# Second graph layer: one tile of gathered rows in 32 moved from GpSimd to SyncE and ScalarE

## The chip, the cores and the metric

One core of one Trainium2 chip runs the whole program. The metric is the device time of one execution in microseconds (us), the median of several. TensorE (PE in the profile), VectorE (DVE), ScalarE (ACT), GpSimd (POOL) and SyncE (SP) each take their own instructions in order. SyncE and ScalarE start transfers on queues of their own (`DMA_DIRECT2D` in the profile); GpSimd starts the indirect ones, whose row numbers lie in SBUF (`DMA_INDIRECT`).

## What is computed

Two graph layers over 12,500 nodes with 48 features and 412,500 edges, each with a residual sum and a layer norm. The change lies in the second layer, which is, cut to what matters:

```
h1  = relu(einsum('ni,rij->nrj', x, weight1) + bias1)     # 8 relations
h2  = einsum('nrj,rjo->nro', h1, weight2)
msg = h2[src, rel_type] * norm                            # one row of 48 floats for each edge
agg = segment_sum(msg, dst, num_segments=12500)
x   = layernorm(x + relu(agg + bias2))
```

The edges come sorted by `dst`.

## The kernel before

The program is a sequence of blocks, and all five engines meet between one block and the next. The first layer's edges, its sums and the node products that write `h2` to HBM come first. `layer1_edges` then does the gather and the segment sum of the second layer, and `layer1_nodes` the rest.

The edges are padded to 404 groups (`NG`) of 8 tiles (`TILES`) of 128 edges (`P`). In `h2` every pair of node and relation is one row of 48 floats, 192 bytes, with the number `src * 8 + rel`. All row numbers lie ready in SBUF as `row_all`. For these inputs the program takes the path called windowed, in which all edges of a group fall into a window of 128 nodes.

In that path four groups make a turn, one for each of four slots (`SLOTS`); 101 turns make the layer. Four engines work on it:

- ScalarE (`stage_rows`, L2150) copies the row numbers of a group from `row_all` into `turn_row[s]` as soon as the fetch that used the slot's numbers in the turn before has landed (`rows_in[s]`), and raises `turn_row_ready`.
- GpSimd (`fetch`, L2120) waits for `turn_row_ready` and for the slot's rows to be used up (`sum_ready` of the group four before), and starts eight indirect transfers of 128 rows into `rows_of[:, s, k, :]`.
- VectorE builds eight matrices of 128 by 128 (`same`, L2203), with the edge's `norm` where the edge belongs to a node of the window, and adds the finished sums to the table `agg` (L2193, L2194).
- TensorE (`pe_windowed`, L2170) waits for the matrices and the rows of the group, multiplies the eight tiles into one sum, and raises `sum_ready`.

SyncE has nothing to do in this block. `wait_in_loop` is a wait followed by an increment of a counter. `value_load` reads a number into a register of an engine; lines 87, 787, 1552 and 2197 do so, with a lower and an upper limit given. Lines 788 and 1553 start a transfer whose place in HBM is such a number.

Of the kernel before, what the change touches and what calls it, by code (L numbers as in the profile page):

```python
# [27 lines left out]
I32 = mybir.dt.int32  # L28
I16 = mybir.dt.int16
U8 = mybir.dt.uint8  # L30
BF16 = mybir.dt.bfloat16
ALU = mybir.AluOpType
ACT = mybir.ActivationFunctionType
AX = mybir.AxisListType

P = 128
N, H, E, R, Z, G, RELS = 12500, 48, 412500, 40, 119, 32, 8
TILES = 8
GE = TILES * P
NG = 4 * -(-E // (4 * GE))  # L40
# [5 lines left out]
NORM_STEPS = STEPS // 2  # L46
LAST_STEPS = 4
SLOTS = 4
NP = STEPS * NS
PAD_NODE = N  # L50
DUMP = NP - P
# [26 lines left out]
def wait_in_loop(eng, c, sem, value):  # L78


    eng.wait_ge(sem, value)
    eng.sem_inc(c["waits_passed"], 1)


def ways(eng, c, body):

    windowed = eng.value_load(c["sorted"][0:1, 0:1], min_val=0, max_val=1)
    with eng.If(windowed == 1):
        body(True)
    with eng.Else():  # L90
        body(False)
# [326 lines left out]
def general_prepare(nc, t, c):  # L418


    with ExitStack() as ctx:
        def sb(name, shape, dt=F32):
            return ctx.enter_context(nc.sbuf_tensor("gp_" + name, shape, dt))

        def sem(name):
            return ctx.enter_context(nc.semaphore("gp_" + name))

        COLS = [P, NG, TILES]
        src_i = sb("src_i", COLS, I32)
        row_i = sb("row_i", COLS, I32)  # L430
        dst_i = sb("dst_i", COLS, I32)
        norm = sb("norm", COLS)
        src_flat = sb("src_flat", [P, FLAT], I32)
        src16 = sb("src16", [P, FLAT], I16)
        pack0 = sb("pack0", [P, NG, 2, TILES])
        edges_in = sem("edges_in")
        out = sem("out")
        step = sem("step")
        pack0_ready = sem("pack0_ready")
        pack0_out = sem("pack0_out")  # L440
        pack1_ready = sem("pack1_ready")
        block = ctx.enter_context(nc.Block())

        def transfers(sp):
            for dst, name in ((src_i, "src"), (row_i, "rel"), (dst_i, "dst"), (norm, "norm")):
                sp.dma_start(dst[:], t[name]).then_inc(edges_in, 16)
            sp.dma_start(src_flat[:], t["src_flat"].rearrange("(p e) -> p e", p=P)).then_inc(edges_in, 16)
            sp.wait_ge(pack0_ready, 1)
            sp.dma_start(t["ids16"][2].rearrange("(p e) -> p e", p=P), src16[:]).then_inc(out, 16)
            sp.dma_start(t["row"], row_i[:]).then_inc(out, 16)  # L450
            sp.dma_start(t["pack0"], pack0[:]).then_inc(pack0_out, 16)
            sp.wait_ge(pack1_ready, 1)
            sp.dma_start(t["pack1"], pack0[:]).then_inc(out, 16)
            sp.wait_ge(out, 48)

        def fills(pool):
            zeros = c["agg0"][:].rearrange("p b f -> p (b f)")[:, 0:NP // (2 * P) * MW]
            for k in range(TILES):
                for half in range(2):
                    pool.dma_start(t["acc0"][k].rearrange("(b p a) f -> b p (a f)", b=2, p=P)[half],  # L460
                                   zeros).then_inc(c["acc0_done"][k], 16)

        def tables(v):
            v.wait_ge(edges_in, 80)
            v.tensor_copy(pack0[:, :, 0, :], c["src_all"][:]).then_inc(step, 1)
            v.tensor_copy(pack0[:, :, 1, :], c["cw_all"][:]).then_inc(step, 1)
            v.tensor_copy(src16[:], src_flat[:]).then_inc(step, 1)
            v.scalar_tensor_tensor(row_i[:].rearrange("p g k -> p (g k)"), src_i[:].rearrange("p g k -> p (g k)"),
                                   float(RELS), row_i[:].rearrange("p g k -> p (g k)"), ALU.mult, ALU.add).then_inc(step, 1)
            v.tensor_scalar(dst_i[:], dst_i[:], P - 1, None, ALU.bitwise_and).then_inc(step, 1)  # L470
            v.wait_ge(step, 5)
            v.sem_inc(pack0_ready, 1)
            v.wait_ge(pack0_out, 16)
            v.tensor_copy(pack0[:, :, 0, :], dst_i[:]).then_inc(step, 1)
            v.tensor_copy(pack0[:, :, 1, :], norm[:]).then_inc(step, 1)
            v.wait_ge(step, 7)
            v.sem_inc(pack1_ready, 1)

        @block.sync
        def _(sp):  # L480
            ways(sp, c, lambda windowed: None if windowed else transfers(sp))

        @block.gpsimd
        def _(pool):
            ways(pool, c, lambda windowed: None if windowed else fills(pool))

        @block.vector
        def _(v):
            ways(v, c, lambda windowed: None if windowed else tables(v))
# [974 lines left out]
    return ap[bass.DynSlice(i * NS, NS), :].rearrange("(a p) f -> p a f", p=P)  # L1464


def layer0_sums_and_nodes(nc, t, c):


# [573 lines left out]
def layer1_edges(nc, t, c):  # L2043


    with ExitStack() as ctx:
# [3 lines left out]
        def sem(name):  # L2050
            return ctx.enter_context(nc.semaphore("e1_" + name))
# [28 lines left out]
        summed_ready = sem("summed_ready")  # L2080
        first_added = sem("first_added")
        next_added = sem("next_added")
        block = ctx.enter_context(nc.Block())
        acc_done = c["acc1_done"]

# [14 lines left out]
        def pool_all(pool, windowed):  # L2100
# [15 lines left out]

            if windowed:
                def fetch(s):
                    for k in range(TILES):
                        nc.gpsimd.indirect_dma_start(rows_of[:, s, k, :], None, t["h2"],  # L2120
                                                     bass.IndirectOffsetOnAxis(ap=turn_row[s][:, k:k + 1], axis=0)).then_inc(rows_in[s], 16)

                for s in range(SLOTS):
                    wait_in_loop(pool, c, turn_row_ready, s + 1)
                    fetch(s)
                with pool.Fori(1, NG // SLOTS) as i:
                    for s in range(SLOTS):
                        wait_in_loop(pool, c, turn_row_ready, i * SLOTS + s + 1)
                        wait_in_loop(pool, c, sum_ready, i * SLOTS + s - (SLOTS - 1))
                        fetch(s)  # L2130
                return
# [9 lines left out]
            for k in range(TILES):  # L2141
                pool.wait_ge(acc_done[k], NG * 16 + 32)

        def stage_rows(act):
            for s in range(SLOTS):
                act.activation(turn_row[s][:], c["row_all"][:, s, :], ACT.Copy).then_inc(turn_row_ready, 1)
            with act.Fori(1, NG // SLOTS) as i:
                for s in range(SLOTS):
                    act.wait_ge(rows_in[s], i * (16 * TILES))
                    act.activation(turn_row[s][:], c["row_all"][:, bass.DynSlice(i * SLOTS + s, 1), :].rearrange("p g k -> p (g k)"),  # L2150
                                   ACT.Copy).then_inc(turn_row_ready, 1)

        def act_all(act):
            with act.Fori(0, NG // 2) as i:
# [9 lines left out]
        def pe_windowed(pe):  # L2164
            with pe.Fori(0, NG // SLOTS) as i:
                for u in range(SLOTS):
                    wait_in_loop(pe, c, onehot_ready, i * SLOTS + u + 1)
                    wait_in_loop(pe, c, rows_in[u], i * (16 * TILES) + 16 * TILES)
                    for k in range(TILES):
                        last = pe.matmul(ps_sum[u % 2][:, 0:H], same[:, u % 2, k, :], rows_of[:, u, k, :],  # L2170
                                         start=(k == 0), stop=(k == TILES - 1))
                    last.then_inc(sum_ready, 1)
# [66 lines left out]

        @block.sync  # L2240
        def _(sp):
            ways(sp, c, lambda windowed: None if windowed else loads(sp))

        @block.gpsimd
        def _(pool):
# [147 lines left out]
def program(nc, t):  # L2393
    with ExitStack() as ctx:
# [13 lines left out]
        t["acc0"] = [dram(f"acc0_{k}", [NP, MW]) for k in range(TILES)]  # L2408
        t["acc1"] = [dram(f"acc1_{k}", [NP, H]) for k in range(TILES)]
        t["h2_wide"] = dram("h2_rows", [NP, RELS * H])  # L2410
        t["h2"] = t["h2_wide"].rearrange("n (r f) -> (n r) f", r=RELS)
        c = {
            "iota_p": sb("iota_p", [P, 1], I32), "iota_row": sb("iota_row", [P, P], I32), "dump": sb("dump", [P, 1], I32),
# [20 lines left out]
        with ExitStack() as edges:  # L2434
            def table(name, dt=F32):
                return edges.enter_context(nc.sbuf_tensor(name, [P, NG, TILES], dt))

            c["cw_all"], c["src_all"] = table("cw_all"), table("src_all")
            c["blk_all"], c["dup_all"] = table("blk_all", BF16), table("dup_all", BF16)
            prepare(nc, t, c)  # L2440
            general_prepare(nc, t, c)
            prepare_nodes(nc, t, c)
            c["layer0_sems"] = []
            layer0_edges(nc, t, c)
            general_layer0_edges(nc, t, c)
        for name, shape, dt in (("row_all", [P, NG, TILES], I32), ("low_all", [P, NG, TILES], F32), ("norm_all", [P, NG, TILES], F32),
                                ("x1", [P, BLOCKS, H], F32)):
            c[name] = sb(name, shape, dt)
        c["node_sems"] = []
        layer0_sums_and_nodes(nc, t, c)  # L2450
        collect_tables(nc, t, c, "c0", t["acc0"], c["agg0"])
        general_layer0_nodes(nc, t, c)
# [53 lines left out]
```

## Time and profile before

| | us |
|---|---|
| median of 3 runs | 9128.12 |
| lowest and highest of them | 9125.99 and 9129.21 |
| the profiled execution, its own time | 9125.67 |
| span of the trace of that execution | 9123.9 |

Durations are read from the profiled execution; its span is the time from the first to the last instruction. An engine's busy time leaves out its register, branch and semaphore instructions and the issuing of transfers; in the trace these carry a q behind the engine's name (SPq, ACTq).

### The profile page before, as it was taken

How to read it: one execution, taken by the hardware profiler on the slowest of the kernel's cores; microseconds unless marked ns; L12 is line 12 of the kernel's file. 1: busy time of each engine (PE TensorE's matmuls, PEld its weight loads, DVE VectorE, ACT ScalarE, POOL GpSimd, SP SyncE). 2: the span in 40 equal slices, each digit the busy share in tenths (PEclk: the TensorE clock that was granted, in tenths of full speed). 3: DMA queues.
4: the chain of work that ended last, by engine and by line, in shares of the span. 5: the costliest groups of instructions: out<-in, count | busy, mean ns of one | idle time of the engine just before them, and what ended most of it. 6: DMA issues, size and time to landing. Idle time of an engine off the chain costs nothing. (4 is left out here: it accounts for less than half of the span.)

```text
span 9123.9 us, 165125 instructions
## 1 busy us (share of the span) xinstructions
PE 5249.4 (58%) x47508; PEld 4520.7 (50%) x47508; DVE 5197.4 (57%) x11123; ACT 2253.1 (25%) x5739; POOL 6573.3 (72%) x6686
## 2 busy tenths in 40 slices
PE   3666668888888888888557333333333333333333
PEld 3555557777777777777435333333333333333332
DVE  8766668888888888888588223333222333322333
ACT  0444444444444444444345000000000000000000
POOL 0677777777777777777664677777777777777775
PEclk9888888888888888888679555555555555555555
DMA  3433344444544444445323111111111111111111
GB/s 117 114 104 103 104 107 129 127 129 127 130 129 128 128 128 129 129 127 129 109 90 106 26 20 20 20 20 20 20 20 20 20 20 20 20 20 20 20 20 27
DMA packets 563850, 682.55 MB, mean 75 GB/s; under 512 B 198451, under 2 KB 425419, under 8 KB 562187
## 3 DMA queue, kind: packets, MB, share of 16 engines
q1 hardware_dynamic: 343147, 497.99, 20.7%
q0 software_dynamic: 206848, 162.58, 9.0%
q10 hardware_dynamic: 13728, 20.45, 0.7%
q8 instruction: 59, 0.97, 0.0%
q14 instruction: 68, 0.56, 0.0%
HBM read 565.14 MB, written 115.30 MB: 75 GB/s over the span
## 5 line engine op out<-in xcount | busy, mean ns | idle before, releaser
L801 POOL DMA_INDIRECT sorted_rows<-e_row,e_place x3232 | 3241.3, 1003 | 1245.2 <-issue 976.2
L2120 POOL DMA_INDIRECT e_rows_of<-h_rows,e_turn_row x3232 | 3049.1, 943 | 1046.4 <-issue 893.8
L2170 PE MATMUL e_ps_sum<-e_rows_of,e_same 128*128 128x48 f32 x6464 | 1462.1, 413 | 2591.3 <-DMA e_rows_of<-h_rows,e_turn_row 2591.3
L2170 PEld LDWEIGHTS e_ps_sum<-e_rows_of,e_same 128*128 128x128 f32 x6464 | 1408.9, 330 | 2644.5 <-issue 2644.5
L2193 DVE SCALAR_TENSOR_TENSOR agg<-e_ps_sum,in_first,agg 128x48 f32 x404 | 108.2, 268 | 2827.4 <-PE e_ps_sum L2170 2827.4
L2203 DVE TENSOR_SCALAR e_same<-e_ps_iota,low_all,norm_all 128x128 f32<-128x128 f32 x3232 | 1063.6, 402 | 0.0
L2150 ACT ACTIVATE e_turn_row<-row_all 128x8 int32 x400 | 83.4, 209 | 3912.9 <-DMA e_rows_of<-h_rows,e_turn_row 3912.9
L815 ACT ACTIVATE e_gated<-e_ps_gate,e_cw_adapt,cw_all 128x48 f32<-128x48 f32 x3232 | 957.0, 407 | 45.1 <-DVE e_cw_adapt L948 43.3
L824 ACT ACTIVATE e_type_row<-e_ps_z 119x1024 bf16<-119x1024 f32 x404 | 413.7, 1024 | 2078.2 <-PE e_ps_z L886 2061.4
L872 PE MATMUL e_ps_z<-e_is_high,z_table 104*128 104x512 bf16 x808 | 289.6, 446 | 765.6 <-DVE e_is_high L932 763.6
L917 PE MATMUL e_ps_emb<-e_back,e_in_node 128*128 128x49 f32 x5920 | 710.7, 275 | 0.0
L917 PEld LDWEIGHTS e_ps_emb<-e_back,e_in_node 128*128 128x128 f32 x5920 | 684.4, 192 | 0.0
L980 DVE SCALAR_TENSOR_TENSOR e_z_masked<-e_ids,iota_pf,e_ps_z 128x1024 bf16<-128x1024 uint8 x404 | 517.2, 1280 | 223.3 <-PE e_ps_z L872 220.7
L853 PEld LDWEIGHTS e_ps_gate<-w2b,silu 113*128 113x128 f32 x3232 | 560.5, 252 | 140.9 <-issue 130.6
L853 PE MATMUL e_ps_gate<-w2b,silu 113*128 113x96 f32 x3232 | 578.4, 339 | 17.1 <-issue 16.0
L910 PEld LDWEIGHTS e_ps_row<-e_window,e_in_window 128*128 128x128 bf16 x9696 | 421.4, 98 | 249.9 <-issue 249.9
L903 PE MATMUL e_ps_pre<-e_attr,w1t 104*112 104x512 f32 x808 | 464.2, 657 | 0.0
L959 DVE SCALAR_TENSOR_TENSOR e_in_node<-e_back,first_of,e_ps_emb 128x1280 f32<-128x1280 f32 x296 | 458.2, 1548 | 5.3
L872 PEld LDWEIGHTS e_ps_z<-e_is_high,z_table 104*128 104x128 bf16 x808 | 54.7, 100 | 802.4 <-issue 801.6
L910 PE MATMUL e_ps_row<-e_window,e_in_window 128*128 128x81 bf16 x9696 | 438.1, 200 | 0.0
L994 DVE TENSOR_TENSOR e_own_rank<-e_in_block,e_ps_rank 128x800 f32<-128x800 bf16 x404 | 396.5, 981 | 17.4 <-PE e_ps_rank L897 14.1
L983 DVE TENSOR_TENSOR e_in_block<-e_ps_rank,blk_all 128x800 bf16<-128x800 f32 x404 | 397.4, 984 | 0.0
(210 smaller groups left out, 7429.6 us busy)
## 6 DMA issues: line engine op xcount, KB each, us to landing
e_ids<-ids SPq DMA_DIRECT2D x808, 256.0 KB
e_back<-sorted_rows SPq DMA_DIRECT2D x296, 250.0 KB
e_attr<-in_attr SPq DMA_DIRECT2D x808, 80.0 KB
e_ids<-ids SPq DMA_DIRECT2D x404, 128.0 KB
sorted_rows<-e_row,e_place POOLq DMA_INDIRECT x3232
e_rows_of<-h_rows,e_turn_row POOLq DMA_INDIRECT x3232, 2.4
s_back<-sorted_rows SPq DMA_DIRECT2D x104, 250.0 KB, 2.6
e_window<-window_rows SPq DMA_DIRECT2D x404, 60.8 KB
```

Source lines behind the costliest of these rows:

```text
L801: nc.gpsimd.indirect_dma_start(t["sorted_rows"], bass.IndirectOffsetOnAxis(ap=place[tt.u][:, k:k + 1], axis=0), row[:, tt.u, k, :], None). ...
L815: last = act.activation(gated[:, k, 0:H], ps_gate[:, k * H:(k + 1) * H], ACT.Identity, bias=cw_adapt[:, k:k + 1], scale=c["cw_all"][:, bas ...
L824: act.activation(type_row[:], ps_z[0:Z, :], ACT.Copy).then_inc(type_row_ready, 1)
L853: last = pe.matmul(ps_gate[:, 0:TILES * H].rearrange("p (b k f) -> p b k f", b=2, k=HALF)[:, :, k, :], c["silu"][:, s, k * P:(k + 1) * P], ...
L903: pe.matmul(ps_pre, c["w1t"][:], attr[:, s, :], start=True, stop=True).then_inc(pre_ready, 1)
L910: last = pe.matmul(ps_row[:, k // HALF, k % HALF * DW:(k % HALF + 1) * DW], in_window[:, s, k * P:(k + 1) * P], window[:, s, n * DW:(n + 1 ...
L917: last = pe.matmul(ps_sum, in_node[:, s, k, :], back[:, u, k, 0:MW], start=(k == 0), stop=(k == SUM_TILES - 1))
L959: v.scalar_tensor_tensor(in_node[:, tt.s, :, :], back[:, tt.u, :, MW].unsqueeze(2).broadcast_to([P, SUM_TILES, P]), c["first_of"][:, bass. ...
L980: v.scalar_tensor_tensor(z_masked[:], ids8[:, s, :], c["iota_pf"][:], ps_z[:], ALU.is_equal, ALU.mult)\
L2120: nc.gpsimd.indirect_dma_start(rows_of[:, s, k, :], None, t["h2"], bass.IndirectOffsetOnAxis(ap=turn_row[s][:, k:k + 1], axis=0)).then_inc ...
L2170: last = pe.matmul(ps_sum[u % 2][:, 0:H], same[:, u % 2, k, :], rows_of[:, u, k, :], start=(k == 0), stop=(k == TILES - 1))
L2203: last = v.tensor_scalar(same[:, s, k, :], ps_iota, low, norm, ALU.is_equal, ALU.mult)
```

## The change

In each turn the last tile (`SIDE_TILE`, 7) of the last slot (`SIDE_SLOT`, 3) is no longer fetched by GpSimd, so GpSimd starts 31 transfers in a turn and not 32. The 128 rows of that tile are fetched by 128 transfers of one row each: SyncE starts those of partitions 0 to 63, ScalarE those of 64 to 127. Each reads the row numbers of its half from a table in HBM, 16 at a time (`SIDE_PART`), into registers. The table, `side_rows`, is filled once by a new block, `side_table`, ahead of the first layer's sums. TensorE waits for the eight new counters ahead of the group of slot 3. SyncE and ScalarE begin the rows of a turn once the last group of the turn before is summed (`sum_ready`); ScalarE places a quarter of its rows behind each of its four `turn_row` copies.

```
+SIDE_SLOT = SLOTS - 1
+SIDE_TILE = TILES - 1
+SIDE_PART = 16
+SIDE_PARTS = 4
+SIDE_GROUPS = NG // SLOTS
...
+def side_table(nc, t, c):
+    with ExitStack() as ctx:
+        rows = ctx.enter_context(nc.sbuf_tensor("st_rows", [SIDE_GROUPS, P], I32))
+        rel = ctx.enter_context(nc.sbuf_tensor("st_rel", [SIDE_GROUPS, P], I32))
...
+        @block.sync
+        def _(sp):
+            sp.dma_start(rows[:], own("src_flat")).then_inc(edges_in, 16)
+            sp.dma_start(rel[:], own("rel_flat")).then_inc(edges_in, 16)
+            sp.wait_ge(scaled, 1)
+            sp.dma_start(t["side_rows"], rows[:]).then_inc(rows_out, 16)
+            sp.wait_ge(rows_out, 16)
+
+        @block.vector
+        def _(v):
+            v.wait_ge(edges_in, 32)
+            v.scalar_tensor_tensor(rows[:], rows[:], float(RELS), rel[:], ALU.mult, ALU.add).then_inc(scaled, 1)
...
                 def fetch(s):
-                    for k in range(TILES):
+                    for k in range(SIDE_TILE if s == SIDE_SLOT else TILES):
...
+        def side_rows(eng, engine, first, done, i, parts):
+            for n in parts:
+                p = first + n * SIDE_PART
+                _, rows = nc.values_load_multi_w_load_instructions(t["side_rows"][bass.DynSlice(i, 1), p:p + SIDE_PART], engines=[engine], min_val=0,
+                                         max_val=NP * RELS - 1)
+                for j, row in enumerate(rows):
+                    eng.dma_start(rows_of[p + j:p + j + 1, SIDE_SLOT, SIDE_TILE, :], t["h2"][bass.DynSlice(row, 1), :]).then_inc(done[n], 16)
+
+        def fetch_rows(sp):
+            side_rows(sp, SP_ENGINE, 0, side_sp, 0, range(SIDE_PARTS))
+            with sp.Fori(1, SIDE_GROUPS) as i:
+                wait_in_loop(sp, c, sum_ready, i * SLOTS)
+                side_rows(sp, SP_ENGINE, 0, side_sp, i, range(SIDE_PARTS))
+            for n in range(SIDE_PARTS):
+                sp.wait_ge(side_sp[n], SIDE_GROUPS * (16 * SIDE_PART))
+
         def stage_rows(act):
             for s in range(SLOTS):
                 act.activation(turn_row[s][:], c["row_all"][:, s, :], ACT.Copy).then_inc(turn_row_ready, 1)
+            side_rows(act, ACT_ENGINE, P // 2, side_act, 0, range(SIDE_PARTS))
             with act.Fori(1, NG // SLOTS) as i:
                 for s in range(SLOTS):
-                    act.wait_ge(rows_in[s], i * (16 * TILES))
+                    act.wait_ge(rows_in[s], i * (16 * (SIDE_TILE if s == SIDE_SLOT else TILES)))
                     act.activation(turn_row[s][:], c["row_all"][:, bass.DynSlice(i * SLOTS + s, 1), :].rearrange("p g k -> p (g k)"),
                                    ACT.Copy).then_inc(turn_row_ready, 1)
+                    if s == 0:
+                        wait_in_loop(act, c, sum_ready, i * SLOTS)
+                    side_rows(act, ACT_ENGINE, P // 2, side_act, i, range(s, s + 1))
...
             with pe.Fori(0, NG // SLOTS) as i:
                 for u in range(SLOTS):
                     wait_in_loop(pe, c, onehot_ready, i * SLOTS + u + 1)
-                    wait_in_loop(pe, c, rows_in[u], i * (16 * TILES) + 16 * TILES)
+                    tiles = SIDE_TILE if u == SIDE_SLOT else TILES
+                    wait_in_loop(pe, c, rows_in[u], i * (16 * tiles) + 16 * tiles)
+                    if u == SIDE_SLOT:
+                        for n in range(SIDE_PARTS):
+                            wait_in_loop(pe, c, side_sp[n], i * (16 * SIDE_PART) + 16 * SIDE_PART)
+                            wait_in_loop(pe, c, side_act[n], i * (16 * SIDE_PART) + 16 * SIDE_PART)
...
-            ways(sp, c, lambda windowed: None if windowed else loads(sp))
+            ways(sp, c, lambda windowed: fetch_rows(sp) if windowed else loads(sp))
...
+        t["side_rows"] = dram("side_rows", [SIDE_GROUPS, P], I32)
...
+        side_table(nc, t, c)
         layer0_sums_and_nodes(nc, t, c)
```

## Rows read from the trace of the kernel before

**Rows 1.** The page's first part: busy time of each engine over the span.

```profile
span 9123.9 us, 165125 instructions
PE 5249.4 (58%) x47508; PEld 4520.7 (50%) x47508; DVE 5197.4 (57%) x11123; ACT 2253.1 (25%) x5739; POOL 6573.3 (72%) x6686
```

**Rows 2.** Busy time by stretch (from, to, length, engines): the second layer's edges.

```profile
5080.00:9100.00 4020.00, 1451.25 (x6416) 1398.45 (x6416) 1211.53 (x4009) 90.60 (x404) 3018.84 (x3200) 0.50 0.13 20
```

**Rows 3.** Line 2120, the indirect transfers: durations in ns, first and last start, idle time.

```profile
L2120 POOL DMA_INDIRECT e_rows_of<-h_rows,e_turn_row x3232: 940/944/1042, 5040.0 to 9072.8; - x191
  issue: 893.8, 2933
  PE e_ps_sum L2170: 90.8, 298
DMA to landing us min/median/max: 2.2/2.4/3.1
```

**Rows 4.** Timeline of one group (start, length, instruction, idle before and releaser).

```profile
5050.05 0.94 POOL L2120 DMA_INDIRECT e_rows_of<-h_rows,e_turn_row  x1 [0.30 <-issue]
5051.29 0.21 ACT L2150 ACTIVATE e_turn_row<-row_all 128x8 int32 x1 [11.98 <-DMA e_rows_of<-h_rows,e_turn_row]
5051.30 3.62 PE L2170 MATMUL e_ps_sum<-e_rows_of,e_same 128*128 128x48 f32 x16 [25.91 <-DMA e_rows_of<-h_rows,e_turn_row]
...
5055.07 0.27 DVE L2193 SCALAR_TENSOR_TENSOR agg<-e_ps_sum,in_first,agg 128x48 f32 x1 [6.71 <-PE e_ps_sum L2170]
...
5060.03 0.94 POOL L2120 DMA_INDIRECT e_rows_of<-h_rows,e_turn_row  x1 [0.30 <-issue]
```

**Rows 5.** Waits from 6000 to 8000 us and over the span (SPq): total, times, longest.

```profile
ACT e_turn_row L2150 <- DMA e_rows_of<-h_rows,e_turn_row: 1965.1, 201, 9.9
PE e_ps_sum L2170 <- DMA e_rows_of<-h_rows,e_turn_row: 1279.5, 201, 6.5
SPq L2046 <- PEq L2046: 4041.5, 1, 4041.5
```

**Rows 6.** Lines 1552 and 1553 at 4504 to 4506 us, then the timeline there.

```profile
L1552 SPq TENSOR_LOAD <-first_row_i x2: 266/272/278, 4504.3 to 4505.4; - x2
L1552 SPq FUSED_REGOPS  x2: 147/149/151, 4504.6 to 4505.7; - x2
L1552 SPq SEQ_ASSERT  x2: 18/18/18, 4504.8 to 4505.9; - x2
L1553 SPq FUSED_REGOPS  x2: 42/42/42, 4504.9 to 4506.0; - x2
L1553 SPq MOVE s_back<-sorted_rows x1: 29/29/29, 4505.0 to 4505.0; - x1
L1553 SPq DMA_DIRECT2D s_back<-sorted_rows x1: 347/347/347, 4505.0 to 4505.0; - x1
...
4505.02 3.64 SPq L1553 DMA_DIRECT2D s_back<-sorted_rows  x4
```

**Rows 7.** Line 87 on ScalarE: the instructions of its value_load.

```profile
L87 ACTq FUSED_REGOPS  x5: 147/162/167, 240.8 to 5037.2; - x5
L87 ACTq SEQ_ASSERT  x5: 18/18/33, 241.0 to 5037.4; - x5
```

**Rows 8.** Line 213, SyncE, and line 1634, ScalarE: durations of issues.

```profile
L213 SPq DMA_DIRECT2D w1t<-in_w1t x2: 287/364/440, 3.8 to 5.5; - x2
L1634 ACTq DMA_DIRECT2D h_rows<-s_h x26: 378/378/433, 4668.1 to 5025.9; - x26
```

**Rows 9.** Line 787: a number read from an input in HBM.

```profile
L787 SPq TENSOR_LOAD <-in_dst_flat_ptr x404: 1072/1277/3188, 245.1 to 4434.9; - x135
L787 SPq TENSOR_LOAD <-in_dst_flat x404: 613/624/1477, 246.6 to 4436.2; - x135
```

**Rows 10.** Line 2019, where the engines meet: first and last to arrive and to leave.

```profile
L2019 SPq DRAIN  x1: 7/7/7, 5035.8 to 5035.8; - x1
L2019 PEldq EVENT_SEMAPHORE  x1: 51/51/51, 5036.9 to 5036.9; - x1
```

More of the change, by code:

```diff
@@ L31 @@
 BF16 = mybir.dt.bfloat16
+SP_ENGINE, ACT_ENGINE = mybir.EngineType.SP, mybir.EngineType.Activation
 ALU = mybir.AluOpType
@@ L425, in sem @@
         def sem(name):
-            return ctx.enter_context(nc.semaphore("gp_" + name))
+            handle = ctx.enter_context(nc.semaphore("gp_" + name))
+            c["spare_sems"].append(handle.num)
+            return handle
         COLS = [P, NG, TILES]
@@ L1464, in node_rows, with own @@
     return ap[bass.DynSlice(i * NS, NS), :].rearrange("(a p) f -> p a f", p=P)
+def side_table(nc, t, c):
+    with ExitStack() as ctx:
+        rows = ctx.enter_context(nc.sbuf_tensor("st_rows", [SIDE_GROUPS, P], I32))
+        rel = ctx.enter_context(nc.sbuf_tensor("st_rel", [SIDE_GROUPS, P], I32))
+        edges_in = ctx.enter_context(nc.semaphore("st_edges_in"))
+        scaled = ctx.enter_context(nc.semaphore("st_scaled"))
+        rows_out = ctx.enter_context(nc.semaphore("st_rows_out"))
+        block = ctx.enter_context(nc.Block())
+        def own(name):
+            return t[name].rearrange("(i u k p) -> i u k p", u=SLOTS, k=TILES, p=P)[:, SIDE_SLOT, SIDE_TILE, :]
+        @block.sync
[9 more added lines that the diff above has]
+            v.scalar_tensor_tensor(rows[:], rows[:], float(RELS), rel[:], ALU.mult, ALU.add).then_inc(scaled, 1)
 def layer0_sums_and_nodes(nc, t, c):
@@ L2082, in layer1_edges @@
         next_added = sem("next_added")
+        side_sp = [ctx.enter_context(nc.semaphore(f"e1_side_sp{n}", num=c["spare_sems"][n])) for n in range(SIDE_PARTS)]
+        side_act = [ctx.enter_context(nc.semaphore(f"e1_side_act{n}", num=c["spare_sems"][SIDE_PARTS + n])) for n in range(2)]
+        side_act += [sem(f"side_act{n}") for n in range(2, SIDE_PARTS)]
         block = ctx.enter_context(nc.Block())
@@ L2146, in stage_rows @@
                 act.activation(turn_row[s][:], c["row_all"][:, s, :], ACT.Copy).then_inc(turn_row_ready, 1)
+            side_rows(act, ACT_ENGINE, P // 2, side_act, 0, range(SIDE_PARTS))
             with act.Fori(1, NG // SLOTS) as i:
                 for s in range(SLOTS):
-                    act.wait_ge(rows_in[s], i * (16 * TILES))
+                    act.wait_ge(rows_in[s], i * (16 * (SIDE_TILE if s == SIDE_SLOT else TILES)))
                     act.activation(turn_row[s][:], c["row_all"][:, bass.DynSlice(i * SLOTS + s, 1), :].rearrange("p g k -> p (g k)"),
                                    ACT.Copy).then_inc(turn_row_ready, 1)
+                    if s == 0:
+                        wait_in_loop(act, c, sum_ready, i * SLOTS)
+                    side_rows(act, ACT_ENGINE, P // 2, side_act, i, range(s, s + 1))
+            for n in range(SIDE_PARTS):
+                act.wait_ge(side_act[n], SIDE_GROUPS * (16 * SIDE_PART))
         def act_all(act):
@@ L2167, in pe_windowed @@
                     wait_in_loop(pe, c, onehot_ready, i * SLOTS + u + 1)
-                    wait_in_loop(pe, c, rows_in[u], i * (16 * TILES) + 16 * TILES)
+                    tiles = SIDE_TILE if u == SIDE_SLOT else TILES
+                    wait_in_loop(pe, c, rows_in[u], i * (16 * tiles) + 16 * tiles)
+                    if u == SIDE_SLOT:
+                        for n in range(SIDE_PARTS):
+                            wait_in_loop(pe, c, side_sp[n], i * (16 * SIDE_PART) + 16 * SIDE_PART)
+                            wait_in_loop(pe, c, side_act[n], i * (16 * SIDE_PART) + 16 * SIDE_PART)
                     for k in range(TILES):
@@ L2440, in program @@
             prepare(nc, t, c)
+            c["spare_sems"] = []
             general_prepare(nc, t, c)
@@ L2486 @@
         "src": src_cols, "dst": dst_cols, "src_flat": src_flat, "dst_flat": dst_flat,
-        "rel": edges(np.asarray(edge_type_8), 0)[0], "dist": edges(np.asarray(edge_weight), 0)[0],
+        "rel": edges(np.asarray(edge_type_8), 0)[0], "rel_flat": edges(np.asarray(edge_type_8), 0)[1], "dist": edges(np.asarray(edge_weight), 0)[0],
         "norm": edges(np.asarray(edge_weight1), 0)[0], "attr": attr,
```

## The prediction

> **What bounds the kernel now.** I read the page first: GpSimd is the busiest engine over the whole span [rows 1], but a share over the span mixes stages, so next comes the stretch of the second layer's edges. There GpSimd is busy 3018.84 of 4020 us, TensorE 1451, VectorE 1212, ScalarE 91 [rows 2]. The reader is to see that three quarters is already the limit: line 2120 starts 3232 transfers between 5040.0 and 9072.8, one every 4032.8 / 3231 = 1.248 us, and its idle time is made of 0.30 us pieces that wait for nothing (the few put to TensorE are as short) [rows 3, 4]. A group is 8 x 1.248 = 9.98 us, a turn 39.94 us, and 101 turns are 4034 us. The waits say the same from the other side: TensorE waits 6.5 us in each group for the rows, ScalarE 9.9 us, SyncE sits the layer out [rows 5].
>
> **What the change takes away.** One of 32 indirect transfers in a turn: 1.248 us, if GpSimd still sets the pace. 101 x 1.248 = 126 us is all there is to win.
>
> **The new chain.** SyncE and ScalarE may begin a turn's rows only at `sum_ready` of the last group of the turn before; TensorE may not begin the last group of this turn until the last of them landed; and its sum is the next `sum_ready`. So the new turn cannot be shorter than: four parts of 16 rows, one landing, one group on TensorE. Nothing runs ahead across it, since the wait stands before the loads too. This length T must be under 38.69 us (31 x 1.248) to stay hidden.
>
> *One row.* The trace has this sequence: lines 1552 and 1553 read a number, test it against its limits and start a transfer at that place. The four transfers that begin at 4505.02 span 3.64 us, so one comes every (3.64 - 0.35) / 3 = 1.097 us [rows 6]. Its parts are the load 0.272, the test 0.149 + 0.018, the address 0.042 + 0.029 and the issue 0.347; they add to 0.857, which leaves 0.24 for six gaps, 0.04 each. Without load: 0.585 + 5 x 0.04 = 0.79 us for each row. The test appears because limits are given, and the change gives limits; it is there on ScalarE too [rows 7]. The issue itself ranges from 0.287 to 0.440 over quite different shapes on SyncE, and is 0.378 on ScalarE [rows 8]; a transfer of one 192-byte row isn't in the trace. Its lower bound is 0.287, its upper 0.440, 0.06 to 0.09 us on either side of what I take, 4 to 6 us in a turn. I keep 0.347, the row in the same sequence. 16 x 0.79 = 12.6 us.
>
> *The loads.* One call reads 16 numbers. A single number from HBM takes 0.62 us [rows 9]. If all 16 come in one trip that is the price: 0.62. If each is a trip of its own, 16 x 0.624 = 9.98; and the address of the table may need the load of a pointer as line 787 does, 1.28 more. That line reads an input; line 1553 reaches a tensor of the program itself with a 0.029 us move, and `side_rows` is such a tensor, so I leave the pointer out of the sum and keep it for the upper end. The pointer load is twice as long as the single one, which speaks for a price by the word, but nothing in the trace shows more than that; I take the middle, 5.3 us. A part is 12.6 + 5.3 = 17.9 us, four are 71.6.
>
> *The rest of T.* From issue to landing 2.4 us [rows 3], of which 0.35 lies inside the issue: 2.05. TensorE's group 3.62, and 0.15 until the next engine moves [rows 4]; 0.1 for the last waits, an estimate. That is 5.9. ScalarE has three more copies in its chain, 0.21 [rows 4] and by estimate 0.09 around it: 0.9. T = 71.6 + 6.8 = 78.4 us for ScalarE, 77.5 for SyncE.
>
> *What else is late.* GpSimd gets the numbers of slot 1 only behind ScalarE's first part, of slot 2 behind the second, of slot 3 behind the third. The last is at 3 x 17.9 + 0.9 = 54.6 us; seven transfers 8.7 and landing end at 65.7, ahead of the side rows at 73.7. So GpSimd waits, but doesn't set the turn. VectorE's additions wait with TensorE and cost nothing more. TensorE's clock is granted at 0.50 in this stretch already (1.2 GHz) [rows 2], with a 6 us wait in every group; I expect the same.
>
> *The new block.* Three transfers on SyncE, two side by side and one behind, 2 x 2.4 us to land, about 0.3 for VectorE's one pass, 0.7 for issues, and one meeting of the engines, 5035.8 to 5036.9, 1.1 us [rows 10]: 7 us, once. Nothing lies beside it.
>
> **Sum.** The profiled execution took 9125.7 us (span 9123.9, 1.8 outside; 2.4 below the median, which is no difference here). 101 x (78.4 - 39.94) = 3884. 9125.7 + 3884 + 7 = 13,017, rounded to 13,020 us: 43% slower.
>
> **Rivals.**
>
> *The 16 numbers share a trip,* wholly or in part, so that a load costs less than the middle. For it: one call. Against: the long pointer load. Wholly: part 12.6 + 0.62 = 13.2, T = 59.7, time 9125.7 + 101 x 19.8 + 7 = 11,130 us; that is the time I give this rival, and it reaches up to the forecast.
>
> The Trainium skill (Runtime: NRT & Kernel Launch, Instruction fetch mechanics) puts a register load at some 200 ns for each register, in bulk too. By that page a load would be, as an estimate, 0.62 + 15 x 0.2 = 3.6 us, T 71.6 and the time 12,330 us, inside this rival; no row here shows a load of more than one number.
>
> *Each number is a trip.* Part 22.6, T 97.1, 14,910 us; with four pointer loads 102.2 and 15,430 us. This is the top of the forecast's own range.
>
> *The test isn't made for each row.* Then a row is 0.79 - 0.167 - 0.08 = 0.54 us, 16 are 8.7. With one trip a part is 9.3, T 44.1, time 9,550; with my middle 14.0, T 62.8, 11,440; with 16 trips 13,330. For it: nothing in the trace shows a call that loads several. Against: every load with limits in the trace has it [rows 6, 7].
>
> *GpSimd keeps the pace: faster.* The row transfers go out so fast that the chain hides. The place that decides first is GpSimd's slot 1: its numbers are staged behind ScalarE's wait for `sum_ready` and its first part. Taking the group in the rows for the last of a turn, GpSimd's slot 0 begins at 5050.05, the sum is ready about 5054.9, slot 1 should begin at 5060.03 [rows 4]. That leaves 5.0 us, less 0.3 for the copy: a part of 4.7 us costs nothing, 5.9 us eats the whole 1.248 that was won, beyond it the turn grows; the chain itself allows (38.69 - 6.8) / 4 = 8.0. 5.9 us for 16 rows is 0.37 us a row with its load, test and address, hardly more than the issue alone [rows 6, 8]. Time if so: 9125.7 - 126 + 7 = 9,007 us.
>
> **How the numbers follow.** Forecast with loads from the middle upward: 0.46. Loads that share a trip: 0.28. No test for each row: 0.16. GpSimd keeps the pace: 0.08. Something that ends near zero: 0.02. All but the last two are slower by far more than 0.2%, about what a measurement of this kernel can tell from no change; a sliver of the no-test case could fall lower than worked out, so slower 0.89, same 0.02, faster 0.09. The first two cases run from 11,130 less 400 for the cheapest issue (64 x 0.06 x 101) to 15,430; with the part of the no-test case that lies inside they hold a little over 8 in 10 less the tails: 10,700 to 15,400 us.
>
> **What would show it.** On SyncE and ScalarE 6464 one-row transfers each of 0.29 to 0.44 us, about 0.79 us apart, each with a test and an assert before it; 404 loads on each, between 0.6 and 11 us, which decides where in the range the time lies. A turn of 60 to 100 us; TensorE's long wait moved to the slot 3 group and put to the side transfers; GpSimd busy about 2950 us (3131 x 0.943) in a stretch grown to some 7,900; its idle time put to ScalarE's copies for slots 1 to 3. Wrong would make me: no test between the issues, issues well under 0.29 us, or loads that lie beside the issues, so that a part stays under 5.9 us.

## The result and the profile after

The changed kernel takes 11,275.39 us (median; 11,273.53 to 11,277.60), the kernel before 9127.06: a ratio of 1.2354, 95% interval 1.2333 to 1.2376. The forecast was 13,020 us in a range of 10,700 to 15,400.

The page of the changed kernel: the span, busy times, one of the transfer queues and three groups of instructions (busy, mean ns, then the idle time before them and what ended most of it).

```profile
span 11271.7 us, 234506 instructions
PE 5232.7 (46%) x47508; PEld 4515.2 (40%) x47508; DVE 5198.0 (46%) x11124; ACT 2247.6 (20%) x5739; POOL 6474.3 (57%) x6585
...
q14 instruction: 1069, 8.76, 0.3%
...
L2159 POOL DMA_INDIRECT e_rows_of<-h_rows,e_turn_row x3131 | 2953.5, 943 | 3274.3 <-ACT e_turn_row L2208 2379.6
L2238 PE MATMUL e_ps_sum<-e_rows_of,e_same 128*128 128x48 f32 x6464 | 1455.3, 412 | 4736.7 <-DMA e_rows_of<-h_rows,e_turn_row 3250.4
L2208 ACT ACTIVATE e_turn_row<-row_all 128x8 int32 x400 | 83.4, 208 | 6073.8 <-issue 6073.8
```

No busy time grew by more than 1 us [rows 1]: the 2148 us by which the span grew lie in no engine's busy time, which leaves out the loads, tests and issues of SyncE and ScalarE. GpSimd's busy time fell by 99 us, 96 of them the 101 transfers; its idle time before line 2159 (line 2120 before) rose from 1046 to 3274 us, and 2380 us of that is put to ScalarE's copies. Read alone, that row names the copies as the cause. The first experiment shows that they aren't.

Where the turn goes is seen on SyncE. Lines 2188 (loads and tests) and 2191 (address and issue) for one turn, 7002 to 7010 us for the first part and 7003 to 7064 us for all four:

```profile
L2188 SPq TENSOR_LOAD <-side_rows_ptr x1: 1001/1001/1001, 7002.4 to 7002.4; - x1
L2188 SPq TENSOR_LOAD <-side_rows x1: 1833/1833/1833, 7003.6 to 7003.6; - x1
L2188 SPq FUSED_REGOPS  x17: 37/147/170, 7003.5 to 7009.3; - x17
L2188 SPq SEQ_ASSERT  x16: 18/18/24, 7005.7 to 7009.5; - x16
...
L2191 SPq MOVE e_rows_of<-h_rows x64: 29/29/38, 7009.6 to 7058.3; - x64
L2191 SPq DMA_DIRECT2D e_rows_of<-h_rows x64: 224/224/277, 7009.7 to 7058.4; - x64
L2191 ACTq DMA_DIRECT2D e_rows_of<-h_rows x64: 217/217/463, 7009.3 to 7055.4; - x64
  PE e_ps_sum L2238: 14.8, 1
```

The part begins at 7002.4 with a pointer load and a load of all 16 numbers, 7005.4; then 16 tests until 7009.5; then 16 issues. They don't overlap. The fourth part's last issue starts at 7058.4. What follows on the other engines (semaphore instructions of line 88; SyncE's end of loop, line 2195, at this turn and over the whole layer; the timeline):

```profile
L88 PEldq EVENT_SEMAPHORE  x3: 51/51/51, 7059.6 to 7060.4; - x3
L88 SPq EVENT_SEMAPHORE  x1: 17/17/17, 7063.5 to 7063.5; - x1
...
L2195 SPq COMPARE_BRANCH  x1: 53/53/53, 7058.7 to 7058.7; - x1
L2195 SPq FUSED_REGOPS  x1: 41/41/41, 7061.4 to 7061.4; - x1
...
L2195 SPq COMPARE_BRANCH  x100: 43/53/58, 5159.9 to 11222.0; - x100
...
7059.86 3.62 PE L2238 MATMUL e_ps_sum<-e_rows_of,e_same 128*128 128x48 f32 x16 [14.76 <-DMA e_rows_of<-h_rows]
```

TensorE's wait passes at 7059.6, 1.2 us after that issue; its group runs 7059.86 to 7063.48; SyncE's wait passes at 7063.5 and the next turn begins. So a turn is 56.3 us of parts and 4.9 us of landing and group: 61.2 us (the 99 turns between the first and the last jump, 5159.9 to 11,222.0, are 61.23 us each), where GpSimd alone needed 39.94 [rows 3]. 101 x 21.2 = 2141 us, and the later start of the layer, 9.3 us (the first GpSimd transfer starts at 5049.3, not at 5040.0), make 2150; the span grew by 2148.

The waits from 6000 to 8000 us (total, times, longest), beside [rows 5]:

```profile
PE e_ps_sum L2238 <- DMA e_rows_of<-h_rows,e_turn_row: 1044.0, 98, 15.3
POOL e_rows_of L2159 <- ACT e_turn_row L2208: 779.6, 131, 9.1
PE e_ps_sum L2238 <- DMA e_rows_of<-h_rows: 485.6, 33, 15.1
```

One group in four, that of slot 3, now waits for the one-row transfers, some 15 us each time. The other waits of TensorE grew too, since GpSimd gets its numbers late. Both are consequences of the turn; the list can't say which sets it.

### The profile page after: what moved, and what is told of

Same layout as the page of the kernel before. It is cut to its first block and busy times, and to the rows that moved or that the text cites. A ratio compares the mean times of both kernels' runs of the same rounds, so it can differ in the third digit from the quotient of the medians.

```text
span 11271.7 us, 234506 instructions
## 1 busy us (share of the span) xinstructions
PE 5232.7 (46%) x47508; PEld 4515.2 (40%) x47508; DVE 5198.0 (46%) x11124; ACT 2247.6 (20%) x5739; POOL 6474.3 (57%) x6585
## 3 DMA queue, kind: packets, MB, share of 16 engines
q14 instruction: 1069, 8.76, 0.3%
## 5 line engine op out<-in xcount | busy, mean ns | idle before, releaser
L2159 POOL DMA_INDIRECT e_rows_of<-h_rows,e_turn_row x3131 | 2953.5, 943 | 3274.3 <-ACT e_turn_row L2208 2379.6
L1008 DVE TENSOR_REDUCE e_rank<-e_own_rank 128x8 f32<-128x800 f32 x404 | 395.3, 978 | 0.0
```

## The experiments

All are edits of the changed kernel; ratios are to the kernel before, timed on the same chip, with 95% intervals. Theory A is the serial chain of the prediction, now with its measured lengths; theory B takes the largest new idle time at its word.

**Copies first.**

```
                 for s in range(SLOTS):
                     act.wait_ge(rows_in[s], ...)
                     act.activation(turn_row[s][:], ...)
-                    if s == 0:
-                        wait_in_loop(act, c, sum_ready, i * SLOTS)
-                    side_rows(act, ACT_ENGINE, P // 2, side_act, i, range(s, s + 1))
+                wait_in_loop(act, c, sum_ready, i * SLOTS)
+                side_rows(act, ACT_ENGINE, P // 2, side_act, i, range(SIDE_PARTS))
```

> ScalarE's four copies of row numbers go ahead of its wait for sum_ready and of all its row transfers; nothing else changes. Theory A (the turn is the serial chain of SyncE's four parts, 56.2 us, one landing and one group on TensorE, 5.0 us): the turn stays 61.2 us and the time 11,275 us, within 30 us, though GpSimd's 2380 us of waiting for the copies vanish or move to another wait. Theory B (GpSimd is held by the late copies, as the profile's largest new idle time says, and that sets the turn): the turn falls to GpSimd's 31 x 1.248 = 38.7 us and the time to about 9,015 us.

Measured: 11,299.37 us, 1.2384 (1.2363 to 1.2405). Theory B falls: its time, 9,015 us, is far off. The waits of this kernel, 6000 to 8000 us:

```profile
PE e_ps_sum L2237 <- DMA e_rows_of<-h_rows: 884.4, 33, 27.4
POOL e_rows_of L2159 <- ACT e_turn_row L2208: 760.5, 33, 24.0
```

GpSimd waits as long as before in total, 760 us, but 33 times and not 131: its four short waits in a turn became one of 23 us at the turn's start, for a copy that itself stands behind the chain. An idle time moves to wherever a slower chain leaves it. This kernel still has a late copy, so what decides is the first line: TensorE's last group of a turn waits up to 27.4 us for the one-row transfers and for nothing of GpSimd's. The 24 us (0.24 us a turn) by which this kernel is slower than the changed one lie in SyncE's loads: the medians are 1.097 us for the pointer and 1.888 for the 16 numbers, 1.077 and 1.852 in the changed kernel, 0.22 us in four parts. The kernel without tests, below, was timed on this run's chip with the copies in their old places, and its loads take 1.103 and 1.887; so the order of the copies need not be the reason.

**Half the rows, in two orders.** Two parts for each engine (`range(HALF)`, 2, for the four parts in `side_rows`' callers and in TensorE's waits), once with the copies as they were and once with the copies first. Both kernels leave out the messages of 64 of the tile's 128 rows, which stay zero.

> SyncE and ScalarE fetch 32 rows of the side tile each, two parts, not 64; the other 64 rows of that tile stay zero, so half of that tile's messages are left out. The order of ScalarE's copies stays that of the changed kernel. Theory A: the chain is 2 x 14.05 + 5.0 = 33.1 us and no longer sets the turn; GpSimd's slot 2 waits for the copy behind ScalarE's second part, 5.0 + 2 x 13.35 + 0.3, then 15 transfers of 1.248 follow: a turn of 50.7 us and 10,225 us. If late copies cost nothing at all, 38.7 us and 9,015 us. Theory B in its plain form (the copies alone set the turn, in the changed kernel too) gives the same 50.7 us here, so this run tells it apart only together with the next.

> Both edits: 32 rows for each engine, the other 64 rows of the side tile left zero (their messages are left out), and ScalarE's four copies first. Theory A: the chain of 33.1 us hides, no copy is late, GpSimd sets the turn with 31 transfers, 38.7 us: about 9,015 us, 1.2% faster than before. A fixed cost of a turn that neither theory has (the jump back of the long loops, GpSimd slowed by the many small transfers) would show as a turn above 38.7 us.

Measured: 10,381.99 us, 1.1378 (1.1359 to 1.1397), and 9013.14 us, 0.9875 (0.9859 to 0.9892). With the chain short and the copies first, GpSimd sets the turn, 38.7 us, and the time is theory A's 9,015. With the copies in their places the turn is longer than theory A's, 52.4 us (99 turns from 5113.5 to 10,299.6) and not 50.7. The forecast left out the time from a copy to GpSimd's first transfer behind it; the timeline of the first of the two kernels:

```profile
7037.87 0.21 ACT L2211 ACTIVATE e_turn_row<-row_all 128x8 int32 x1 [38.22 <-issue]
7039.05 0.94 POOL L2160 DMA_INDIRECT e_rows_of<-h_rows,e_turn_row  x1 [10.77 <-ACT e_turn_row L2211]
```

From 7038.08 to 7039.05 it is 1.0 us of the missing 1.7; the rest was not followed up. So the late copies are a second limit, behind the chain: harmless while the turn of the chain is 61 us, worth 13.6 us a turn when it is forecast at 33.

**No range test.**

```
-max_val=NP * RELS - 1)
+max_val=NP * RELS - 1, skip_runtime_bounds_check_because="...")
```

> The row numbers are loaded without the range test; all else as in the changed kernel. Theory A: 64 tests of 0.255 us leave each chain, 16.3 us: SyncE's turn is 44.9 us or a little less, ScalarE's first copy lets GpSimd finish a turn in 43.3 us, so 44.9 us and about 9,640 us. Rival: the tests lie in the shadow of something else (instruction fetch, landing) and the turn stays near 61 us, 11,275 us.

Measured: 9729.92 us, 1.0665 (1.0648 to 1.0683): 1545 us less than the changed kernel, 15.3 us a turn. The tests were in the chain. The edit does one thing more: SyncE's loop body shrinks from 340 instructions to 212, and three stalls of 0.34 us between instructions of the body, 1.0 us in a turn of the changed kernel, go with it; a run that takes out the one and keeps the other was not made.

The turn is 45.9 us, 1.0 above the forecast. SyncE's parts alone fell from 56.3 to 39.5 us (7021.8 to 7061.3), so with 4.9 us of landing and group its chain would allow 44.4, and the turn is now set on GpSimd's side. Two things in this kernel's trace are near the size of the miss: the 1.0 us behind a copy, and TensorE's new waits, now that GpSimd's rows land last and the waits come behind them. Line 88 at 7016 to 7018.2 us, nine waits ahead of one group:

```profile
L88 PEldq EVENT_SEMAPHORE  x9: 51/51/51, 7016.7 to 7018.0; - x9
```

The first passes when GpSimd's rows have landed; the eight behind it are met already, and the last still begins 1.3 us after the first. The group starts 1.4 us behind its first wait, at 7018.14; in the changed kernel it was 0.26 us behind the wait that came last. Which of the two costs how much was not tried.

**Numbers in SBUF.** The table goes into one partition of SBUF at the start of the block, and `side_rows` loads from there.

```
+        numbers = sb("numbers", [1, SIDE_GROUPS, P], I32)
...
+            sp.dma_start(numbers[:], t["side_rows"].unsqueeze(0)).then_inc(numbers_in, 16)
...
-t["side_rows"][bass.DynSlice(i, 1), p:p + SIDE_PART]
+numbers[0:1, bass.DynSlice(i, 1), p:p + SIDE_PART].rearrange("o i p -> o (i p)")
```

> The table of row numbers is brought into SBUF once at the start of the second layer's edges, and each engine loads its 16 numbers from there, not from HBM; tests, transfers and the order of the copies stay. Theory A: the pointer load of 1.0 us goes, and the 16-number load of 1.85 us becomes something between the 0.27 us of one number from SBUF and 0.27 + 15 x 0.082 = 1.5 us (0.082 is what each number past the first costs from HBM in the changed kernel, (1.85 - 0.62) / 15). A part is 10.9 to 12.1 us, a turn 49.6 to 54.4, the time 10,120 to 10,600 us. Rival: the loads from HBM are not in the chain, 11,275 us.

Measured: 10,501.83 us, 1.1509 (1.1490 to 1.1529), 7.7 us a turn less than the changed kernel: inside the range, and the loads were in the chain too. The load of 16 numbers from SBUF, by line 2190 of this kernel:

```profile
L2190 SPq TENSOR_LOAD <-e_numbers x404: 1137/1142/1231, 5050.0 to 10435.3; - x135
```

**First load ahead of the wait** (with the copies first): the loads and tests of a turn's first part stand before `wait_in_loop(..., sum_ready, ...)` on both engines; `numbers_of` holds them, and `ready` hands their 16 numbers to `side_rows`.

```
+                ready = numbers_of(SP_ENGINE, 0, i)
                 wait_in_loop(sp, c, sum_ready, i * SLOTS)
-                side_rows(sp, SP_ENGINE, 0, side_sp, i, range(SIDE_PARTS))
+                side_rows(sp, SP_ENGINE, 0, side_sp, i, range(SIDE_PARTS), ready)
```

> Copies first, and the load and tests of each turn's first 16 numbers, 7.1 us, stand ahead of the wait for sum_ready on both engines; the rest as in the changed kernel. Theory A: they fill the time in which SyncE waits for the landing and TensorE's group, 4.9 us, of which the jump back of the loop already takes 2.7. So not all 7.1 us are won: SyncE never waits any more and its own instructions set the turn, 56.2 + 2.8 = 59.0 us, about 11,070 us, 1.8% under the changed kernel. If the jump back cost nothing, 61.2 - 4.9 = 56.3 us and 10,790 us. Rival (the wait's place doesn't matter): 11,290 us.

Measured: 11,107.55 us, 1.2172 (1.2152 to 1.2192), within 40 us of theory A's 11,070 and 192 us less than with the copies first alone. At the turn's end at 7005 us SyncE's jump (line 2203) and first load (line 2197) lie like this:

```profile
L2203 SPq COMPARE_BRANCH  x1: 53/53/53, 7005.8 to 7005.8; - x1
L2203 SPq MOVE  x1: 34/34/34, 7008.4 to 7008.4; - x1
...
L2197 SPq TENSOR_LOAD <-side_rows_ptr x1: 1162/1162/1162, 7008.5 to 7008.5; - x1
```

SyncE no longer waits for TensorE's sum in any turn; it is in the chain without a break, and the 2.6 us from the jump to the next instruction, which landing and group hid in the changed kernel, are paid.

**All three edits** (copies first, no test, numbers in SBUF), with all 128 rows fetched as the change wants, and the same with the first load ahead.

> Copies first, no range test, numbers in SBUF; all 128 rows are fetched by SyncE and ScalarE, 64 each. Theory A: a part is 16 x 0.41 = 6.6 us and a load of 0.3 to 1.5 us, so the chain is 4 x (6.9 to 8.1) + 5.0 = 32.6 to 37.4 us, under GpSimd's 38.7: the change then gives what GpSimd's missing transfer is worth, about 9,013 us, 1.2% faster than before. If a load of 16 numbers from SBUF costs more than 1.8 us, the chain sets the turn again and the time is above that. Rival: 12,928 transfers of one row slow GpSimd's own or the rows' landing, and the time stays at or above 9,127 us.

> The kernel with copies first, no test and numbers in SBUF, and the first load of a turn ahead of the wait as well. Theory A: GpSimd sets the turn in both, so 9,013 us as without it; only if the chain without it is longer than 38.7 us does this one win up to 1.5 us a turn, 150 us.

Measured: 9015.62 us, 0.9878 (0.9862 to 0.9895), and 9008.95 us, 0.9874 (0.9857 to 0.9890). Both beat both kernels; the load ahead adds nothing that can be told. In the first of the two GpSimd is back to one transfer after another, and SyncE waits for TensorE's sum 6.7 us in a turn (672.4 / 100). Its stretch of the layer (busy times, clock, DMA), line 2161 and SyncE's waits:

```profile
5080.00:8980.00 3900.00, 1447.81 (x6432) 1401.74 (x6431) 1205.52 (x4011) 78.64 (x403) 2930.17 (x3106) 0.50 0.15 20
...
L2161 POOL DMA_INDIRECT e_rows_of<-h_rows,e_turn_row x3131: 938/944/1042, 5048.3 to 8961.6; - x196
  issue: 928.8, 3030
...
  ACT e_turn_row L2213: 2.3, 5
...
SPq L88 <- PE e_ps_sum L2242: 672.4, 100, 11.2
```

3131 transfers in 3913 us are one every 1.250 us, 1.248 before [rows 3]: 12,928 transfers of one row beside them slow GpSimd's by next to nothing.

## Why the prediction came out as it did

- **GpSimd sets the old turn, and one transfer in 32 is worth 126 us at most.** Right: freed of the chain, the kernel gains 107 us (1.2%), which is 126 less some 12 us for the new block and some 7 us because GpSimd's transfers come every 1.250 us and not every 1.248.
- **The new turn is a serial chain: four parts, a landing, a group.** Right, shown by halving the parts, by taking out tests and loads one at a time, and by the copies, whose order made next to no difference while the chain was long.
- **A row costs 0.79 us.** The test was right: 0.147 + 0.018 and two gaps, for each of the 16 numbers. The issue was not: 0.224 us on SyncE and 0.217 on ScalarE, under the 0.287 that I gave as the lower bound [rows 8], and the address 0.066 for 0.071. A row measured 0.255 + 0.406 = 0.66 us, 8.2 us a turn below the forecast. The bound was the shortest issue that the trace of before has. That it came from transfers of many rows doesn't explain the miss: the new block's write of the table, 101 rows, was issued in 0.223 us too (line 1494). What makes an issue short was not tried.
- **A load of 16 numbers costs 5.3 us.** Too much: 1.83 us. Sixteen numbers share most of a trip; each past the first costs (1.83 - 0.62) / 15 = 0.08 us [rows 9]. The rival that said so had 0.28, and this is the term that was off most. The pointer load, which I left out because a transfer reaches the program's own tensors by a move, was there, 1.08 us (median) in each part. Together 2.9 for 5.3, 9.6 us a turn. The Trainium skill (Runtime: NRT & Kernel Launch, Instruction fetch mechanics) gives some 200 ns for each register; the measurement, 81 ns from HBM and (1.142 - 0.272) / 15 = 58 ns from SBUF [rows 6], differs and decides.
- **Landing 2.05 us after the issue.** 1.2 us from the issue's start to TensorE's wait, so 1.0 after it. The 2.4 us were GpSimd's transfers' [rows 3].
- **ScalarE's chain is the longer.** Wrong by a little: its issues come every 0.39 us, SyncE's every 0.41, and SyncE ended last, 7058.4 against 7055.4.
- **GpSimd waits for late copies but doesn't set the turn.** Right, and the step that the profile after would most easily have turned around.
- **The new block costs 7 us.** Too little: 11.9 us, from 4500.0, where SyncE leaves the meeting ahead of it, to 4511.9, where it leaves the one behind it. The 2.4 us to land were GpSimd's here too: SyncE waits 6.9 us for VectorE's pass, which stands behind the two first transfers, and 3.6 us for the write. The layer starts only 9.3 us later because what comes ahead ended 3.5 us sooner in this execution (4500.0 for 4503.6).

```profile
L1056 SPq EVENT_SEMAPHORE  x1: 17/17/17, 4500.0 to 4500.0; - x1
L1478 SPq EVENT_SEMAPHORE  x1: 17/17/17, 4511.9 to 4511.9; - x1
...
SPq L1494 <- DVE st_rows L1500: 6.9, 1, 6.9
SPq L1478 <- DMA side_rows<-st_rows: 3.6, 1, 3.6
```

- **TensorE's clock stays at 0.50, 1.2 GHz.** Right: 0.50 over the layer, in the kernel with all edits too.

The measured turn is 61.2 us for 78.4. Rows and loads are 17.8 us less than forecast, the parts as a whole 15.3 (56.3 for 71.6): gaps around the loads and the three stalls inside SyncE's loop body, which the sum didn't have, take most of the difference back. The sign, the mechanism and the range held; the point was 15% high because two of its terms, load and issue, were mis-sized the same way. The case given the largest chance, loads from the middle upward, did not come true; the rival in which the numbers share a trip did. That its 11,130 us lies so near the measured time is in part luck: its load was 2.3 us a part too cheap, its rows 2.1 us a part too dear.

## What to carry to other kernels

Before work is moved to an idle engine, write down the loop that it closes: what it waits for, every instruction that it issues one after the other (loads, tests, addresses, issues), its landing, and the consumer that releases the next round; the idle engine's share of busy time says nothing about that loop. When several engines idle after a change, the one with the most idle time need not be the cause; undo its wait alone and see whether the time moves. And a move that fails for its length may pay once the loop is cut below the old limit: here tests, loads and the order of four copies made the difference between 23.5% slower and 1.2% faster.

## What the hardware showed unexpectedly

- **A long loop body costs a stall at its jump.** The queue called instruction carried 1069 packets in the changed kernel, ten more for each turn, 68 in the kernel before, and 74 to 75 in the kernels with half the rows or without tests. In the changed kernel, 340 instructions in a turn of SyncE, it stands still 2.6 us behind the jump (7058.7 to 7061.4 above); landing and group cover it. In the kernel without tests, 212 instructions, it is 0.3 us (line 2195 of that kernel):

```profile
L2195 SPq COMPARE_BRANCH  x1: 45/45/45, 7015.6 to 7015.6; - x1
L2195 SPq FUSED_REGOPS  x1: 41/41/41, 7015.9 to 7015.9; - x1
```

  The Trainium skill (Runtime: NRT & Kernel Launch, Instruction fetch mechanics) says that a branch to code that isn't resident has to fetch it first; the trace agrees, with ten packets and 2.6 us at each turn of the long body and neither at the short one.
- **A wait that is already met isn't free on TensorE:** eight in a row took 1.3 us, some 0.16 each.
- **One row's issue from a register costs 0.41 us with its address,** a row by GpSimd 1.248 / 128 = 0.01. Two more engines, 64 rows each in a turn, together relieve GpSimd of one transfer.
